# Attention scores of two heads: from two stacked products on 128 rows of TensorE to three products on 64 rows each, both heads issued together

## The chip, the cores and the metric

The kernel runs on all 8 cores of one Trainium2 chip. Each core runs the same program on its own share of the data, and no core exchanges anything with another. The metric is the device time of the slowest core, in microseconds (us), as the median of several runs. Lower is better.

A core has engines that run in parallel, each through its own list of instructions in order: PE (TensorE: matmuls and transposes into PSUM; the loading of the stationary operand is shown as PEld), DVE (VectorE), ACT (ScalarE), POOL (GpSimd) and SP (SyncE, which here only issues DMAs). They are held together by semaphores that the kernel sets by hand.

## What is computed

One layer: attention with a residual and a layer norm, then a mixture of 16 experts with top 2 routing plus a shared expert, again with a residual and a layer norm. The change touches attention alone:

```python
# x: (4, 1024, 128); 16 heads of width 64
q = einsum('bse,hde->bhsd', x, Wq) + bq      # and k, v in the same way
scores = einsum('bhsd,bhtd->bhst', q, k) / 8
scores = where(causal, -inf, scores)
att = softmax(scores, axis=-1) / 8
z = einsum('bhst,bhtd->bhsd', att, v)
z.reshape(b, s, h * dh) @ proj
```

Core 2b + i works on batch b and on heads 8i to 8i + 7, over all 1024 tokens. Because of the way in which the reference reshapes z, these eight heads give half of the batch's output rows, so that each core finishes 512 rows by itself.

## The kernel before

**Tiling.** The eight heads of a core are four pairs (NPAIR = 4, index n). The two heads of a pair (h = 0 and 1) lie on partitions 0 to 63 and 64 to 127. The 1024 query rows are 8 tiles of 128 (QT = 8, index qt). A step g = 8n + qt is one row tile of one pair; a turn is one head of one step, turn = 2g + h, and there are 64 turns. By causality, tile qt has scores of width w = (qt + 1) x 128, so that the work grows from tile 0 to tile 7 and starts again with the next pair.

**A turn.** On PE: `scores(g, h)` (L481) writes 128 x w scores into `ps_s[:, h]` (two PSUM banks per head) and adds the causal mask to the last 128 columns by one more matmul (identity times mask, bf16, L508). DVE takes the row maxima (`maxima`, L812), ACT the exponentials with their row sums (`exponentials`, L712, which reads the scores from PSUM; a second short instruction reads the sum), DVE the reciprocal of the sum (L817), POOL multiplies (L338). Four turns later (T_LAG = 4) PE transposes the probabilities block by block (L522) and ACT and DVE copy the transposed blocks to SBUF (L688, L690). PE multiplies them with v (`weighted_values`, L540) in three parts per two steps, in three turns of every four. In fixed turns PE also does one of the shared uses of the bank `ps_m`: the q and k projections of the next pair (`project`, turns 7, 9, 11, 15 of pair 0 and 3, 7, 13, 15 of pairs 1 and 2), the projection out (`project_out`, turn 11 of a pair), a transpose and the gate. What they make is taken by ACT (`take_hi`, L703) and by DVE, one turn after the turn in which PE made it (`take_lo`, L796; `first_moments`, L825 to L829), and `first_norm` (L833) follows in turn 14.

**Precision.** q and k are kept as a high and a low part, both in fp32r: hi + lo. A score is the sum of the products hi x hi, hi x lo and lo x hi. With 64 rows per head, half of the array's 128 rows would be idle, so the kernel stacks: SP copies by DMA the parts into `q2[n % 2]` and `k2[n % 2]` such that one head's k2 holds k hi above k lo, and two matmuls over 128 rows (i = 0, 1) give the products. Only the first four tiles of pair 0 (`g < DIRECT`, DIRECT = 4) use three products on the 64 rows of `qk`, one head after the other, since the copies are not there yet. The copies are 60 DMAs (28 for q, 32 for k, L296 and L298), and PE waits for them by `stacked[0]` before tile 0 and `stacked[1]` before tile 4 of a pair.

**What sets the order.** Everything is written out by hand. The lines on which this case turns are, in `scores(g, h)`:

```python
at_least(pe, exp_done, 2 * g + h - 1)
...
nc.tensor.matmul(score_cols(g, h)[:, c0:c1], q2[n % 2][:, h, i, tile], k2[n % 2][:, h, c0:c1], ...)
```

`exp_done` counts exponentials. So head h of step g needs the exponential of the same head of step g - 1 (which has read the bank that is now written over), and no more. PE then does in each turn `scores`, `transposes(turn - 4)`, the part of `weighted_values`, and the shared use. DVE does in each turn `maxima`, `copy_probs(turn - 4)`, `reciprocals(turn - 1)`, then what the turn before left in `ps_m`. ACT does `copy_probs(turn - 4)`, `exponentials`, then `take_hi` or `take_z`. After the turns, PE goes on with the experts (`gate_up`).

## Time and profile before

| | |
|---|---|
| median of 3 runs | 201.41 us (200.7 to 201.87) |
| the profiled execution, first to last instruction of the slowest core | 200.2 us |
| spans of the eight cores | 197.2 to 200.2 us |
| PE busy (matmuls) | 184.0 us, 92% of the span |
| DVE, ACT, POOL busy | 118.9, 106.0, 81.0 us |

The profile's page gives for each engine its busy time, groups of instructions by line with their mean duration, and what ended the idle time before them. Matmuls overlap in their records, since the next one enters the array while the last one drains: a group's busy time divided by its count is not the time from one start to the next. That time is read from the timeline, where each row begins with its start and its length.

### The profile page before, as it was taken

The page shows a single profiled execution, that of the slowest core. Times are in us where ns is not written, and L with a number is a line of the kernel's source. Part 1 is how long each engine was busy: PE and PEld are TensorE (multiplying, and loading weights), DVE is VectorE, ACT ScalarE, POOL GpSimd, SP SyncE. Part 2 cuts the span into 40 slices and gives each one's busy share as a digit, 9 for nine tenths or more (in the row PEclk, how much of TensorE's full clock was granted, in tenths as well). Part 3 has the DMA queues.
Part 4 walks back from the last instruction along what each step waited for, and adds up shares of the span by engine and source line. Part 5 has one row for each costly group of instructions (what it writes and reads, how often), then busy time and mean ns, then how long its engine had stood idle before and what let it go on. Part 6 is the DMA issues. An engine that isn't in the chain of part 4 may idle for free.

```text
span 200.2 us, 4499 instructions; the slowest of 8 cores (197.2 to 200.2 us)
## 1 busy us (share of the span) xinstructions
PE 184.0 (92%) x1228; PEld 132.8 (66%) x1228; DVE 118.9 (59%) x316; ACT 106.0 (53%) x242; POOL 81.0 (40%) x120
## 2 busy tenths in 40 slices
PE   6399999999999999999999999989989999977790
PEld 2175667676756867675786766658657778978580
DVE  0438877855547568563756957476871436426663
ACT  0543467777646766775667666455786322063200
POOL 4483424345353442513255286986782000100032
PEclk9999999999999999999999999999999999996997
DMA  4879970861926940291693039160000032000010
GB/s 118 231 245 202 224 225 10 177 141 35 224 60 106 216 101 3 50 226 43 116 221 89 0 65 227 25 108 3 2 0 0 3 58 51 2 0 0 0 29 26
DMA packets 18583, 18.32 MB, mean 92 GB/s; under 512 B 9984, under 2 KB 11904, under 8 KB 18560
## 3 DMA queue, kind: packets, MB, share of 16 engines
q1 hardware_dynamic: 18272, 17.77, 39.0%
q10 hardware_dynamic: 288, 0.27, 0.4%
q8 instruction: 11, 0.18, 0.4%
q14 instruction: 12, 0.10, 0.2%
HBM read 4.14 MB, written 0.26 MB: 22 GB/s over the span
## 4 chain that ended last, share of the span: by engine, by line
PE 85%; issue 4%; DVE 3%; ACT 3%; DMA 2%; POOL 0%; SPq 0%; POOLq 0%; DVEq 0%; ACTq 0%
PE ps_s L504 19%; PE ps_z L540 19%; PE ps_t L522 16%; PE ps_s L442 9%; PE ps_m L442 6%; PE ps_t L626 4%; PE ps_m L552 4%; PE ps_s L508 2%; DMA raw<-xT 2%; PE ps_z L442 1%; PE ps_s L458 1%; PE ps_s L609 1%; PE ps_t L458 1%; PE ps_z L609 1%; ACT bv L742 1%
## 5 line engine op out<-in xcount | busy, mean ns | idle before, releaser
L338 POOL TENSOR_SCALAR probs<-probs,rinv 128x128 f32<-128x128 f32 (+7 forms) x64 | 47.7, 746 | 66.5 <-DVE rinv L817 66.5
L812 DVE TENSOR_REDUCE negmax<-ps_s 128x1 f32<-128x128 f32 (+7 forms) x64 | 48.4, 755 | 33.2 <-PE ps_s L508 32.8
L712 ACT ACTIVATE probs<-ps_s,negmax 128x128 f32<-128x128 f32 (+7 forms) x64 | 47.6, 743 | 24.2 <-DVE negmax L812 23.4
L504 PE MATMUL ps_s<-k,q 128*128 128x512 f32 (+3 forms) x176 | 45.4, 369 | 0.9 <-ACT probs L712 0.7
L522 PE MATMUL ps_t<-ident,probs 128*128 128x128 f32 x288 | 42.8, 275 | 0.8 <-ACT pt L688 0.6
L540 PE MATMUL ps_z<-pt,v 128*64 128x256 f32 (+1 forms) x320 | 40.2, 371 | 0.6 <-DVE pt L690 0.4
L504 PEld LDWEIGHTS ps_s<-k,q 128*128 128x128 f32 x176 | 28.5, 189 | 14.2 <-issue 11.4
L688 ACT COPY pt<-ps_t 128x512 f32<-128x512 f32 (+3 forms) x48 | 25.5, 531 | 22.8 <-PE ps_t L522 22.6
L522 PEld LDWEIGHTS ps_t<-ident,probs 128*128 128x128 f32 x288 | 30.8, 141 | 2.0 <-issue 1.5
L690 DVE COPY pt<-ps_t 128x128 f32<-128x128 f32 (+3 forms) x48 | 23.3, 485 | 8.4 <-PE ps_t L522 8.3
L540 PEld LDWEIGHTS ps_z<-pt,v 128*64 128x64 f32 x320 | 19.9, 136 | 12.4 <-issue 6.8
L442 PE MATMUL ps_s<-xn,split 128*128 128x256 f32 x108 | 17.3, 310 | 2.3 <-DVE probs L910 2.3
L409 POOL TENSOR_TENSOR veps<-mv,epst 128x1 f32<-128x1 f32 x8 | 1.5, 190 | 42.0 <-DVE mv L829 21.1
L442 PEld LDWEIGHTS ps_s<-xn,split 128*128 128x128 f32 x108 | 15.0, 208 | 3.5 <-issue 2.8
L442 PE MATMUL ps_m<-split 128*128 128x512 f32 x48 | 15.2, 424 | 0.0
L508 PE MATMUL ps_s<-maskb,identb 128*128 128x128 bf16 x64 | 14.7, 230 | 0.0
L508 PEld LDWEIGHTS ps_s<-maskb,identb 128*128 128x128 bf16 x64 | 6.1, 95 | 10.5 <-issue 9.1
L712 ACT ACTIVATION_READ_ACCUMULATOR probs<-ps_s,negmax 128x1 f32 x64 | 12.5, 195 | 0.0
L817 DVE RECIPROCAL rinv<-rowsum 128x1 f32<-128x1 f32 x64 | 9.8, 153 | 0.0
L742 ACT ACTIVATE bv<-ps_s 128x256 f32<-128x256 f32 x12 | 4.6, 384 | 8.8 <-PE ps_s L442 8.3
L442 PEld LDWEIGHTS ps_m<-split 128*128 128x128 f32 x48 | 7.9, 190 | 1.8 <-issue 1.2
L910 DVE TENSOR_TENSOR raw<-bv,ps_s 128x256 f32<-128x256 f32 x6 | 2.5, 421 | 9.6 <-ACT bv L742 9.6
(116 smaller groups left out, 187.9 us busy)
## 6 DMA issues: line engine op xcount, KB each, us to landing
q<-qk SPq DMA_DIRECT2D x28, 256.0 KB, 3.8
k<-qk SPq DMA_DIRECT2D x32, 128.0 KB, 3.6
zs<-zt SPq DMA_DIRECT2D x16, 128.0 KB, 3.0
raw<-w_gate_up SPq DMA_DIRECT2D x2, 512.0 KB, 5.6
pw<-proj SPq DMA_DIRECT2D x1, 512.0 KB, 8.4
wd<-w_down SPq DMA_DIRECT2D x1, 512.0 KB, 7.9
raw<-w_qk SPq DMA_DIRECT2D x1, 384.0 KB, 7.4
raw<-xT ACTq DMA_DIRECT2D x1, 256.0 KB, 2.8
```

The source lines that it names most:

```text
L338: nc.gpsimd.tensor_scalar(row, row, rinv[:, h, g % RING:g % RING + 1], SCALE, ALU.mult, ALU.mult).then_inc(probs_done, 1)
L442: last = nc.tensor.matmul(bank, a[x], b[y], start=i == 0, stop=i == 2 and not open_end)
L504: nc.tensor.matmul(score_cols(g, h)[:, c0:c1], q2[n % 2][:, h, i, tile], k2[n % 2][:, h, c0:c1], start=i == 0, stop=i == 1 and c1 < w)
L508: nc.tensor.matmul(score_cols(g, h)[:, w - P:w], identb[:, :], maskb[:, :], start=False, stop=True).then_inc(scores_done, 1)
L522: last = nc.tensor.transpose(ps_t[:, u % 2, (kt - k0) * P:(kt - k0 + 1) * P], probs[:, h, g % RING, kt * P:(kt + 1) * P], ident[:, :])
L540: last = nc.tensor.matmul(ps_z[h * DH:(h + 1) * DH, i0 * P:2 * P], v[:, kt, cols], pt[:, h, gm % 2, kt, i0:2, :].rearrange("p i q -> p (i ...
L552: last = nc.tensor.matmul(ps_m[:, 0:E], zs[:, q].rearrange("p h r -> p (h r)"), pw[:, q, :], start=q == 0, stop=q == HP - 1)
L688: nc.scalar.copy(dst, src).then_inc(evac_act, 1)
L690: nc.vector.tensor_copy(dst, src).then_inc(evac_dve, 1)
L712: nc.scalar.activation(probs[:, h, g % RING, 0:w], score_cols(g, h), ACT.Exp, bias=negmax[:, h, g % RING:g % RING + 1], accum_out=rowsum[: ...
L812: nc.vector.tensor_reduce(negmax[:, h, g % RING:g % RING + 1], score_cols(g, h), AX.X, ALU.max, negate=True).then_inc(max_done, 1)
L817: nc.vector.reciprocal(rinv[:, h, g % RING:g % RING + 1], rowsum[:, h, g % RING:g % RING + 1]).then_inc(rinv_done, 1)
```

## The change

`scores(g, h)` becomes `scores(g)`, called in the even turns: it issues both heads of a step, alternating head 0 and head 1 matmul by matmul. Each head uses its own 64 partitions of `qk`, for all three products. The stacked copies, their DMAs and their semaphores are gone; `qk` itself is now doubled by pair (`qk[:, n % 2]`). The mask, too, is added on 64 rows: two matmuls per head, with a second copy of identity and mask whose halves are swapped, so that head 0 stays on rows 0 to 63 and head 1 on rows 64 to 127. In tiles 0 to 3 the scores of odd steps use the second bank of a head; tiles 0 and 4 to 7 wait until both exponentials of the step before are done.

```diff
-                def scores(g, h):
+                def scores(g):
                     n, qt = divmod(g, QT)
                     w = (qt + 1) * P
-                    rows = slice(h * DH, (h + 1) * DH)
+                    hi, lo = qk[:, n % 2, 0], qk[:, n % 2, 1]
                     tile = slice(qt * P, (qt + 1) * P)
-
-                    at_least(pe, exp_done, 2 * g + h - 1)
+                    heads = [slice(0, DH), slice(DH, P)]
+
+                    at_least(pe, exp_done, 2 * g if qt == 0 or qt >= HALF else 2 * g - 2)
+                    if qt == 0:
+                        pe.wait_ge(m_freed, M_OF["qk", n, 1] + 1)
+                    elif qt == HALF:
+                        pe.wait_ge(m_freed, M_OF["qk", n, 3] + 1)
+                    for c0 in range(0, w, BANK):
+                        c1 = min(c0 + BANK, w)
+                        for i, (x, y) in enumerate(((hi, hi), (hi, lo), (lo, hi))):
+                            for h in range(2):
+                                nc.tensor.matmul(score_cols(g, h)[:, c0:c1], x[heads[h], 0, tile],
+                                                 y[heads[h], 1, c0:c1], start=i == 0, stop=i == 2 and c1 < w)
                     if g == 0:
-
-                        pe.wait_ge(m_freed, M_OF["qk", 0, 1] + 1)
-                    elif n > 0 and qt == 0:
-                        pe.wait_ge(stacked[0], stacked_by(n, 0))
-                    elif qt == DIRECT:
-                        if n == 0:
-                            pe.wait_ge(stacked[0], stacked_by(n, 0))
-                        pe.wait_ge(stacked[1], stacked_by(n, 1))
-                    if g < DIRECT:
-                        three_products(score_cols(g, h), [x[rows, 0, tile] for x in (qk_hi, qk_lo)],
-                                       [x[rows, 1, 0:w] for x in (qk_hi, qk_lo)], open_end=True)
-                    else:
-                        for i in range(2):
-                            for c0 in range(0, w, BANK):
-                                c1 = min(c0 + BANK, w)
-                                nc.tensor.matmul(score_cols(g, h)[:, c0:c1], q2[n % 2][:, h, i, tile],
-                                                 k2[n % 2][:, h, c0:c1], start=i == 0, stop=i == 1 and c1 < w)
-                    if g == 0 and h == 0:
                         pe.wait_ge(consts, 1)
-                    nc.tensor.matmul(score_cols(g, h)[:, w - P:w], identb[:, :], maskb[:, :], start=False,
-                                     stop=True).then_inc(scores_done, 1)
+                    for swap in range(2):
+                        for h in range(2):
+                            last = nc.tensor.matmul(score_cols(g, h)[:, w - P:w], identb[heads[h], swap, :],
+                                                    maskb[heads[h], swap, :], start=False, stop=swap == 1)
+                            if swap == 1:
+                                last.then_inc(scores_done, 1)
...
-                    if turn < TURNS:
-                        scores(*divmod(turn, 2))
+                    if turn < TURNS and turn % 2 == 0:
+                        scores(turn // 2)
...
-                    if n > 0 and which == 0:
-                        act.wait_ge(stacked[chunk], stacked_by(n - 1, chunk))
-                    nc.scalar.activation(qk_hi[:, which, cols], qk_bank(n, j), ACT.Identity,
+                    if n > 1 and which == 0:
+                        act.wait_ge(scores_done, 2 * QT * (n - 1))
+                    nc.scalar.activation(qk[:, n % 2, 0, which, cols], qk_bank(n, j), ACT.Identity,
                                          bias=bias).then_inc(m_hi, 1)
```

How PE's list changes at the widest tile (step 23: pair 2, tile 7). In these rows k,q are the stacked copies, qk the plain halves. Before, the two heads of the step and the first head of the next one:

```order
L504 MATMUL ps_s<-k,q 128x512 [waits exp_done]
L504 MATMUL ps_s<-k,q 128x512 x3
L508 MATMUL ps_s<-maskb,identb 128x128
L522 MATMUL ps_t<-ident,probs 128x128 [waits probs_done,evac_act]
L522 MATMUL ps_t<-ident,probs 128x128 x3
L522 MATMUL ps_t<-ident,probs 128x128 [waits evac_dve]
L522 MATMUL ps_t<-ident,probs 128x128
L540 MATMUL ps_z<-pt,v 64x256 x2
L540 MATMUL ps_z<-pt,v 64x128 x2
L504 MATMUL ps_s<-k,q 128x512 [waits exp_done]
L504 MATMUL ps_s<-k,q 128x512 x3
L508 MATMUL ps_s<-maskb,identb 128x128
```

and now, where L477 are the products, L483 the mask, L499 the transposes, L517 the product with v and L422 the projection of the next pair:

```order
L477 MATMUL ps_s<-qk 128x512 [waits exp_done]
L477 MATMUL ps_s<-qk 128x512 x11
L483 MATMUL ps_s<-maskb,identb 128x128 x4
L499 MATMUL ps_t<-ident,probs 128x128 [waits probs_done,evac_act]
L499 MATMUL ps_t<-ident,probs 128x128 x3
L499 MATMUL ps_t<-ident,probs 128x128 [waits evac_dve]
L499 MATMUL ps_t<-ident,probs 128x128
L517 MATMUL ps_z<-pt,v 64x256 x2
L517 MATMUL ps_z<-pt,v 64x128 x2
L499 MATMUL ps_t<-ident,probs 128x128 [waits probs_done,evac_act]
```

Eight products and two mask matmuls per step have become twelve and four, and the second head's have moved ahead of the first head's transposes: between this block and the next step's there are only the transposes of two turns, the products with v and the shared use.

The same for the end of this step and the start of the next one on PE, before:

```order
L442 MATMUL ps_m<-split 128x512 [waits m_freed]
L442 MATMUL ps_m<-split 128x512 x2
L504 MATMUL ps_s<-k,q 128x128 [waits exp_done,stacked_first]
L504 MATMUL ps_s<-k,q 128x128
L508 MATMUL ps_s<-maskb,identb 128x128
```

and now:

```order
L422 MATMUL ps_m<-split 128x512 [waits m_freed]
L422 MATMUL ps_m<-split 128x512 x2
L477 MATMUL ps_s<-qk 128x128 [waits exp_done,m_freed]
L477 MATMUL ps_s<-qk 128x128 x5
L483 MATMUL ps_s<-maskb,identb 128x128 x4
```

The wait on the stacked copy has gone. The wait on `exp_done` bears the same name and another count: before it asked for the exponential of head 0 of step 23, and now for both heads'. The lists of DVE and ACT keep their instructions and their order. SP's list loses its 60 copies and keeps the loads, the moves of z and the stores.

## Rows read from the trace of the kernel before

**Rows 1.** Page: busy us (share of span) of each engine.
```profile
PE 184.0 (92%) x1228; PEld 132.8 (66%) x1228; DVE 118.9 (59%) x316; ACT 106.0 (53%) x242; POOL 81.0 (40%) x120
```

**Rows 2.** Page, costliest groups: busy, mean ns, idle before and its releaser.
```profile
L504 PE MATMUL ps_s<-k,q 128*128 128x512 f32 (+3 forms) x176 | 45.4, 369 | 0.9 <-ACT probs L712 0.7
```

**Rows 3.** Timeline of PE, pair 0: first scores of tile 3, of the next pair.
```profile
24.06 0.96 PE L442 MATMUL ps_s<-qk 64*128 64x512 f32 x3
...
44.99 0.33 PE L504 MATMUL ps_s<-k,q 128*128 128x128 f32 x2
```

**Rows 4.** Timeline of PE, pair 2: first scores of tiles 3, 4 and 6.
```profile
92.30 0.73 PE L504 MATMUL ps_s<-k,q 128*128 128x512 f32 x2
...
96.06 0.79 PE L504 MATMUL ps_s<-k,q 128*128 128x512 f32 x4
...
103.87 1.05 PE L504 MATMUL ps_s<-k,q 128*128 128x512 f32 x4
```

**Rows 5.** Timeline of PE, pair 2, tile 7, up to the next pair's first scores.
```profile
109.09 1.09 PE L504 MATMUL ps_s<-k,q 128*128 128x512 f32 x4
110.03 0.23 PE L508 MATMUL ps_s<-maskb,identb 128*128 128x128 bf16 x1
110.09 0.83 PE L522 MATMUL ps_t<-ident,probs 128*128 128x128 f32 x6
110.85 0.87 PE L540 MATMUL ps_z<-pt,v 128*64 128x256 f32 x8
111.65 1.19 PE L504 MATMUL ps_s<-k,q 128*128 128x512 f32 x4
112.69 0.23 PE L508 MATMUL ps_s<-maskb,identb 128*128 128x128 bf16 x1
112.75 0.83 PE L522 MATMUL ps_t<-ident,probs 128*128 128x128 f32 x6
113.34 0.94 PE L442 MATMUL ps_m<-split 128*128 128x512 f32 x3
114.11 0.34 PE L504 MATMUL ps_s<-k,q 128*128 128x128 f32 x2
```

**Rows 6.** Timeline of PE, pair 3: first scores of tile 3 and of tile 7.
```profile
126.88 0.73 PE L504 MATMUL ps_s<-k,q 128*128 128x512 f32 x2
...
142.88 1.19 PE L504 MATMUL ps_s<-k,q 128*128 128x512 f32 x4
```

**Rows 7.** Timeline of DVE, pair 2: end of tile 6, then tile 7.
```profile
106.38 0.28 DVE L825 TENSOR_TENSOR x1pre<-ps_m,x_rows 128x128 f32<-128x128 f32 x1
...
107.34 1.09 DVE L812 TENSOR_REDUCE negmax<-ps_s 128x1 f32<-128x896 f32 x1
...
110.36 1.22 DVE L812 TENSOR_REDUCE negmax<-ps_s 128x1 f32<-128x1024 f32 x1 [1.66 <-PE ps_s L508]
111.50 0.41 DVE L690 COPY pt<-ps_t 128x256 f32<-128x256 f32 x1
...
111.90 0.73 DVE L796 SCALAR_TENSOR_TENSOR qk<-ps_m,bqs,qk 128x512 fp32r<-128x512 f32 x1
112.55 0.73 DVE L833 TENSOR_SCALAR x<-x1pre,mv,rstd 128x128 f32<-128x128 f32 x1
113.19 1.21 DVE L812 TENSOR_REDUCE negmax<-ps_s 128x1 f32<-128x1024 f32 x1
```

**Rows 8.** Timeline of ACT, pair 2, tile 7, second head.
```profile
114.56 1.11 ACT L712 ACTIVATE probs<-ps_s,negmax 128x1024 f32<-128x1024 f32 x1 [0.46 <-DVE negmax L812]
115.57 0.19 ACT L712 ACTIVATION_READ_ACCUMULATOR probs<-ps_s,negmax 128x1 f32 x1
```

**Rows 9.** Groups by form: busy, mean ns, idle before.
```profile
L712 ACT ACTIVATE probs<-ps_s,negmax 128x512 f32<-128x512 f32 x8 | 5.5, 687 | 5.5 <-DVE negmax L812 5.5
```

**Rows 10.** Clock: PE timeline, then us, PE, PEld, DVE, ACT, POOL busy, PEclk, DMA.
```profile
181.18 4.53 PE L442 MATMUL ps_s<-xn,split 128*128 128x256 f32 x24 [2.29 <-DVE probs L910]
...
181.00:184.40 3.40, 3.23 (x15) 3.26 (x16) 2.20 (x15) 0.61 (x3) 0.00 (x0) 0.50 0.00 0
```

More of the change, by code:

```diff
@@ L49 @@
 RING = 3
-DIRECT = QT // 2
+HALF = QT // 2
 T_LAG = 4
@@ L150, in layer @@
         wd = sb("wd", [P, NT, E])
-        qk = sb("qk", [P, 2, 2, S], F32R)
-        qk_hi, qk_lo = qk[:, 0], qk[:, 1]
-        q2 = [sb(f"q2{i}", [P, 2, 2, S], F32R) for i in range(2)]
-        k2 = [sb(f"k2{i}", [P, 2, S], F32R) for i in range(2)]
+        qk = sb("qk", [P, 2, 2, 2, S], F32R)
         v = sb("v", [P, QT, HCOLS])
@@ L166, in layer @@
         ident = sb("ident", [P, P])
[L167 to L168 removed]
+        identb = sb("identb", [P, 2, P], BF16)
+        maskb = sb("maskb", [P, 2, P], BF16)
         zeros = sb("zeros", [P, BANK], BF16)
@@ L243, in score_cols @@
         def score_cols(g, h):
-            return ps_s[:, h, 0:(g % QT + 1) * P]
+            first = (g % 2) * BANK if g % QT < HALF else 0
+            return ps_s[:, h, first:first + (g % QT + 1) * P]
         def qk_bank(n, j):
@@ L285, in _ @@
                 sp.dma_start(wd[:, ROUTED, :], d["ws_down"]).then_inc(late_in, 16)
-                def stack(n, chunk):
-                    sp.wait_ge(m_freed, M_OF["qk", n, 2 * chunk + 1] + 1)
-                    cols = slice(chunk * BANK, (chunk + 1) * BANK)
-                    for h in range(2):
-                        own = slice(h * DH, (h + 1) * DH)
-                        for half in range(2):
-                            to = slice(half * DH, (half + 1) * DH)
-                            if n > 0 or chunk > 0:
-                                sp.dma_start(q2[n % 2][to, h, :, cols].bitcast(F32), qk[own, :, 0, cols].bitcast(F32)
-                                             ).then_inc(stacked[chunk], 16)
-                            sp.dma_start(k2[n % 2][to, h, cols].bitcast(F32), qk[own, half, 1, cols].bitcast(F32)
-                                         ).then_inc(stacked[chunk], 16)
-                stack(0, 0)
-                stack(0, 1)
                 sp.wait_ge(wv_split, 1)
@@ L511, in transposes @@
+                    if g == 0:
+                        pe.wait_ge(consts, 1)
+                    for swap in range(2):
+                        for h in range(2):
[3 more added lines that the diff above has]
+                                last.then_inc(scores_done, 1)
                 def transposes(g, h):
@@ L795, in take_lo @@
                     bias = bqs[:, n:n + 1] if which == 0 else bqk[:, 1, n:n + 1]
-                    nc.vector.scalar_tensor_tensor(out=qk_lo[:, which, cols], in0=qk_bank(n, j), scalar=bias,
-                                                   in1=qk_hi[:, which, cols].bitcast(F32), op0=ALU.add,
+                    nc.vector.scalar_tensor_tensor(out=qk[:, n % 2, 1, which, cols], in0=qk_bank(n, j), scalar=bias,
+                                                   in1=qk[:, n % 2, 0, which, cols].bitcast(F32), op0=ALU.add,
                                                    op1=ALU.subtract).then_inc(m_freed, 1)
```

27 lines of the change are left out of this document (13 added, 14 removed).

## The prediction

> **What bounds the kernel now.** I read the page's busy times first: PE is busy for 92% of the span, DVE and ACT for little over half [rows 1]. Then what PE waits for: of all its scores, 0.9 us of waiting in the whole run, 0.7 of it for an exponential [rows 2]. So PE's own list is the bound, and the way from scores over maximum to exponential lies beside it. Then the timeline of one wide step, tile 7 of pair 2, for what a step takes and in what order [rows 5]: head 0's scores start at 109.09, head 1's at 111.65, the next step's at 114.11. The step takes 5.02 us. Last, what DVE and ACT do with these scores [rows 7, 8]. Head 0's maximum starts at 110.36, while PE is at other work, and the exponential of head 1 is over at 115.76, which is 1.65 us after the next step's scores have begun. That is allowed, since they ask for head 0's exponential only. This overlap is the one thing that the change takes away.
>
> **The scores themselves.** Four products of 512 columns and the step to the mask take 0.94 us (109.09 to 110.03), 0.235 each; after a change in how the array is split (from the 64-column products with v) they take 1.04 (111.65 to 112.69), 0.1 more. The mask takes 0.065 [rows 5]. So tile 7 now costs 0.94 + 1.04 + 2 x 0.065 = 2.11 us for its two heads. If the two 64-row halves run together, a pair of products costs what one costs: 6 pairs x 0.235 = 1.4, two pairs of masks 0.13, 0.1 on entry and 0.1 on leaving the halves: 1.73, or 0.38 less. By the same count, with 0.12 for 256 columns, 0.175 for 384 and 0.11 for 128 (a load of 128 columns: six transposes in 0.59 us before the projection [rows 5]), tiles 0 to 7 change by +0.08, -0.12, -0.08, -0.25, -0.11, -0.37, -0.38 and -0.38, in sum -1.6 us per pair. Against it: leaving one split for another costs 0.1 each time. Six transposes take 0.76 until the products with v and 0.59 until the projection [rows 5]; I round the 0.17 down to 0.1 by the two times above. The entry was paid already where products with v come ahead, in odd steps; even steps pay it anew, 4 x 0.1. So PE's list gets shorter by 1.2 us per pair. In pair 0, tiles 0 to 3 ran three products one head after the other, 0.96 us for one head of tile 3 with its drain [rows 3]; there I take 2.0 us off for tiles 0 to 2 (about 0.6 per step of PE's time, of which most is PE-bound). Alone that gives 7 us less.
>
> That the halves run together no row of before shows, as no two neighbours there use different rows. The bounds are two: together (0.235 for a pair) or one after the other (0.47). What is nearest is the products with v, which alternate between column halves: 8 of them take 0.80 until the next scores, 0.1 of it for the change [rows 5], 0.09 per record of up to 256 columns. That is no faster than one after the other would be at the rate of the scores, but it is another data type, so it decides little. I take together. A sentence apart: the Trainium skill, TensorE: Matmul & The Clock Gate, Part 3 (Packing small matmuls), says that matmuls on different row groups run concurrently; by it the sum above holds, without it 23 us are added (rival 2).
>
> **The wait that is added.** Tiles 4 to 7 and tile 0 now wait until both exponentials of the step before are done. Behind that wait on PE stand all later transposes and products. The chain from one step's first score to the next one's, for tile 7 of pairs 1 and 2, in order: last mask starts after 0.1 + 1.4 + 0.07 = 1.57; to the maximum's start 0.33 (110.03 to 110.36); maximum of head 0 1.14 (to 111.50); copy and reciprocal 0.40 (to 111.90); `take_lo` 0.65; `first_norm` 0.64 (to 113.19); maximum of head 1 1.21; hand-over 0.16 (114.40 to 114.56); exponential and its sum 1.20 (to 115.76) [rows 5, 7, 8]; hand-over to PE 0.3, an estimate from the 0.33 above. Sum 7.60 us. PE's other work in the step (5.02 - 2.11 = 2.9 us) fits in the 6 us behind the scores, so all of it is hidden and the chain is the step: 7.60 against 5.02.
>
> The same for the others, with maxima and exponentials shorter by 0.13 and 0.11 per 128 columns (maxima 1.22 and 1.09 us at 1024 and 896 columns; exponentials 1.11 at 1024 and 0.69 at 512) [rows 7, 8, 9]:
> Tile 6: scores 1.40, 0.33, 1.01, copy and reciprocal 0.27, `first_moments` 0.96 (106.38 to 107.34), 1.09, 0.16, 1.10, 0.3: 6.62.
> Tile 5: 1.22, 0.33, 0.88, 0.07, 0.96, 0.16, 0.99, 0.3: 4.91, and some 0.25 more as ACT still has head 0's exponential and `take_z`: 5.15.
> Tile 4: 1.20, 0.33, 0.74, 0.07, `take_lo` 0.65, 0.82, 0.16, 0.88, 0.3: 5.15.
> Tile 3: 0.87, 0.33, 0.61, 0.07, 0.69, 0.16, 0.78, 0.3: 3.81.
> Tiles 0 to 2 wait for the step before the last one, whose exponentials are over: no chain, and with the entry about +0.1 us in all.
> Tiles 3 to 7 sum to 28.3, against 114.11 - 92.30 = 21.8 now [rows 4, 5] (tiles 4 and 5 together 10.3 against 7.8, tile 6 6.6 against 5.2): **+6.5 us** in each of pairs 1 and 2.
> Pair 0: `take_lo` stands in tiles 4, 5 and 6, and taking v in tile 3: 4.7, 5.15, 5.6, 6.3, 6.6, sum 28.35 against 44.99 - 24.06 = 20.93 [rows 3]: +7.4, less the 2.0 from above: **+5.4**.
> Pair 3 (no projections on PE or `take_lo`, but the gate's small operations on DVE): tiles 3 to 6 4.0, 4.65, 5.2, 6.85, sum 20.7 against 142.88 - 126.88 = 16.0 [rows 6]: +4.7; tile 7 is followed by the experts, which wait for both exponentials already, -0.2: **+4.5**.
> Attention in sum: 5.4 + 6.5 + 6.5 + 4.5 + 0.2 = +23.1 us.
>
> A rule that speaks against this change, in sentences that the sum doesn't need: the Trainium skill, TensorEngine Tiling (Array Packing), PSUM Bottleneck, says that packing speeds up TensorE and not the reading of PSUM, which may then become the bottleneck. The trace agrees: the two maxima and one exponential of tile 7, 3.5 us, are as long as ever. By the packing alone the time would be 7 us less, by this rule it is bound by the readers.
>
> **What costs nothing.** The 60 copies and SP's waits go; PE waited for them nowhere that the rows show, so no gain. The added work on POOL for mask and identity is a handful of operations before its first input has come. The added waits on `m_freed` are for q and k parts that are done turns before. `take_hi`'s new wait has been met long ago.
>
> **The clock.** After PE had idled 2.29 us (to 181.18), the granted clock in 181.0 to 184.4 was 0.50 of full, 1.2 instead of 2.4 GHz [rows 10]. Tile 7 of pairs 1 and 2 will leave PE idle for about 7.60 - 1.73 - 2.9 = 3 us, tile 4 for some 2. Bounds: no fall, or six falls of 3.4 us at half speed in which PE is the bound (1.7 us each). I take one, +1.7.
>
> **Sum.** 200.2 + 23.1 + 1.7 = 225.0 for the span; the profiled execution's span is 1.2 under the median of 201.41, so 226.2. Forecast: **226 us**, slower.
>
> **Rivals.**
> 1. The exponentials keep up, and PE stays the bound: the packing's 7 us come off, 194.5. For it: DVE and ACT are busy for 59% and 53% only. Against it: what decides is not their load but whether 6.0 us (7.60 - 1.57) fit behind tile 7's scores, where PE has 2.9 us of work. It would need both heads' chains to overlap as they do now. Chance 0.05. This is the one on the other side.
> 2. The change doesn't do what it says: the halves stream one after the other. Then 36 blocks of 128 columns per pair, three products, cost once more 0.053 us each: 5.8 per pair, 23 in all, and all of it is in the chain or on PE: 249. For it: the products with v show no gain from alternating. Against it: nothing in the rows. Chance 0.13.
> 3. The halves stream together and their weight loads do not: 0.22 instead of 0.11 to 0.12 for pairs of 128 and 256 columns, 0.22 for 384. That is 1.6 us per pair, 6.4 in all: 232. Chance 0.12.
> 4. DVE's extras (`take_lo`, `first_moments`, `first_norm`, about 9 us in all) mostly don't land between the two maxima: 217. DVE's order is fixed by hand, so little speaks for it. Chance 0.07.
> The forecast itself has 0.63, with 218 to 235 as its own range (no fall of the clock to six, and 0.1 us per hand-over either way over 19 chains).
>
> The range of 214 to 242 takes in the forecast and rivals 3 and 4 and leaves out 1 and 2, some 0.18. Faster by over 0.5% (about what a measurement of this kernel can tell): 0.05, rival 1. Within 0.5%: 0.02, where the chain would have to take back just the gain. Slower: 0.93.
>
> **What would show it.** Scores: the twelve products and first masks of tile 7 take 1.5 us, and two heads' products start together (rivals 2 and 3: 2.9, or 0.2 per small pair). Chain: tile 7 of pairs 1 and 2 takes 7.6 us from first score to first score, tile 4 about 5.2, tiles 1 and 2 about 4 as now; PE's scores wait for the exponential some 20 times, 2 to 3 us at most, where now it is 0.7 us in all; PE's share falls from 92% to about 77%. DVE's maximum of head 1 starts 2.8 us after head 0's in tile 7 of pair 2, with the same four operations between. The clock: one or two stretches at half within attention. Wrong would be the whole argument if PE's scores showed no wait for the exponentials, or if the tiles 4 to 7 were as long as before.

## The result, and the profile after

| | before | after |
|---|---|---|
| median | 201.41 us | 228.61 us (227.98 to 228.9, 4 runs) |
| ratio | | 1.132, 95% interval 1.128 to 1.137 |
| span of the profiled execution, slowest core | 200.2 us | 226.9 us (cores 223.7 to 226.9) |
| PE busy | 184.0 us, 92% | 186.7 us, 82% |
| granted clock of PE, by core | 0.980 to 0.995 | 0.942 to 0.967 |

The changed kernel is 27 us slower; 226 had been forecast. First the page: busy time of each engine, the granted clock in 40 slices (tenths of full speed; a 6 or 7 among the nines is a slice with a stretch at half speed), the shares of the chain that ended last, and the costliest groups (busy, mean ns, idle before and its releaser).

```profile
PE 186.7 (82%) x1380; PEld 132.8 (59%) x1380; DVE 116.5 (51%) x316; ACT 105.7 (47%) x242; POOL 81.9 (36%) x125
...
PEclk9999999996999999699979996999996999999998
...
PE 63%; DVE 12%; issue 11%; ACT 9%; DMA 2%; DVEq 0%; POOL 0%; ACTq 0%; SPq 0%; POOLq 0%
...
L477 PE MATMUL ps_s<-qk 64*128 64x512 f32 (+3 forms) x288 | 35.0, 364 | 22.7 <-ACT probs L689 22.7
```

The last row answers to [rows 2]: PE's scores waited 0.7 us for exponentials in the whole run, now 22.7. The table of waits (us in total, times, longest us) has the same:

```profile
DVE negmax L789 <- PE ps_s L483: 55.2, 29, 3.1
...
PE ps_s L477 <- ACT probs L689: 22.7, 18, 2.3
```

It also shows the other end of the loop: DVE's maxima wait 55.2 us for scores. The two wait for each other in turn.

The same step as in [rows 5], tile 7 of pair 2, in the timeline of PE (start us, length us, count, and in brackets the idle time before and its releaser):

```profile
128.10 1.67 PE L477 MATMUL ps_s<-qk 64*128 64x512 f32 x12 [1.13 <-ACT probs L689]
129.57 0.33 PE L483 MATMUL ps_s<-maskb,identb 64*128 64x128 bf16 x4
129.83 0.87 PE L499 MATMUL ps_t<-ident,probs 128*128 128x128 f32 x6
130.63 0.87 PE L517 MATMUL ps_z<-pt,v 128*64 128x256 f32 x8
131.43 0.87 PE L499 MATMUL ps_t<-ident,probs 128*128 128x128 f32 x6
132.38 0.93 PE L422 MATMUL ps_m<-split 128*128 128x512 f32 x3
135.61 0.55 PE L477 MATMUL ps_s<-qk 64*128 64x128 f32 x6 [2.29 <-ACT probs L689]
...
137.30 1.98 PE L517 MATMUL ps_z<-pt,v 128*64 128x256 f32 x8
139.21 1.49 PE L499 MATMUL ps_t<-ident,probs 128*128 128x128 f32 x7
...
141.91 0.62 PE L477 MATMUL ps_s<-qk 64*128 64x256 f32 x6
```

Twelve products take 1.47 us until the first mask, where eight took 0.94 + 1.04 before. The halves do run together. PE is done with the step at 133.3, and its next scores start at 135.61: 7.51 us after 128.10, against 5.02. (The last rows are those of the next step, tile 0; experiment 4 comes back to them.) DVE and ACT in the same step, the answer to [rows 7, 8]; first DVE, then ACT:

```profile
129.96 1.23 DVE L789 TENSOR_REDUCE negmax<-ps_s 128x1 f32<-128x1024 f32 x1 [2.98 <-PE ps_s L483]
131.10 0.41 DVE L667 COPY pt<-ps_t 128x256 f32<-128x256 f32 x1
131.43 0.15 DVE L794 RECIPROCAL rinv<-rowsum 128x1 f32<-128x1 f32 x1
131.50 0.73 DVE L773 SCALAR_TENSOR_TENSOR qk<-ps_m,bqs,qk 128x512 fp32r<-128x512 f32 x1
132.15 0.73 DVE L810 TENSOR_SCALAR x<-x1pre,mv,rstd 128x128 f32<-128x128 f32 x1
132.79 1.21 DVE L789 TENSOR_REDUCE negmax<-ps_s 128x1 f32<-128x1024 f32 x1
```

```profile
134.15 1.11 ACT L689 ACTIVATE probs<-ps_s,negmax 128x1024 f32<-128x1024 f32 x1 [0.87 <-DVE negmax L789]
135.16 0.19 ACT L689 ACTIVATION_READ_ACCUMULATOR probs<-ps_s,negmax 128x1 f32 x1
```

From 129.96 on this is one unbroken chain: maximum, four other operations of DVE, maximum, exponential, and 0.26 us after the end of its sum (135.35) the next scores. Last, the clock. Five stretches of attention on this core, all at half speed (columns as in [rows 10]):

```profile
51.50:54.90 3.40, 3.40 (x17) 2.12 (x15) 1.47 (x4) 1.07 (x4) 1.12 (x1) 0.51 0.00 0
...
92.50:95.90 3.40, 3.40 (x22) 2.22 (x19) 1.47 (x4) 0.94 (x3) 0.35 (x1) 0.50 0.00 0
116.40:119.80 3.40, 3.40 (x24) 2.53 (x21) 1.88 (x3) 1.42 (x4) 0.80 (x1) 0.50 0.01 2
136.90:140.30 3.40, 3.40 (x16) 1.94 (x15) 1.48 (x4) 0.95 (x3) 1.93 (x2) 0.50 0.00 0
171.00:174.40 3.40, 3.40 (x22) 2.15 (x18) 2.17 (x7) 1.40 (x2) 0.25 (x1) 0.50 0.00 0
```

Each begins 0.4 to 1.5 us after a score for which PE had waited 1.6 to 2.3 us, and PE is busy all through it. Not every such wait has one: tile 5 of pair 1 came after 2.13 us and kept full speed. On the core shown of the kernel before, none fell within attention. Its one among the experts, behind a wait of 2.29 us in [rows 10], is gone, though the wait is the same; there the 24 products took 4.53 us, and now 3.13:

```profile
209.14 3.13 PE L422 MATMUL ps_s<-xn,split 128*128 128x256 f32 x24 [2.29 <-DVE probs L887]
```

**Where the 26.7 us of span are**, from the first scores of each pair (before: 14.05, 44.99, 79.48, 114.11, tile 7 of pair 3 at 142.88, end 200.2; after: 14.14, 50.07, 92.08, 135.61, 169.71, 226.9). The clock's part is the length of a step with a fall less that of the same step without one (tile 0: 6.05, 6.29 and 6.30 us, against 4.46 in pair 1 and 4.72 in pairs 2 and 3, which they take in experiment 4, where none of them has a fall; tile 5 of pair 2: 6.20 against 4.97 in pair 1). The other cores agree: tile 0 of pair 3 takes 6.28 to 6.34 us on all eight, each with a fall there, and tile 0 of pair 2 takes 4.72 on the one core without a fall in it.

| stretch | longer by | of it clock | rest | forecast without clock |
|---|---|---|---|---|
| pair 0 | 4.99 | 0 | 5.0 | 5.4 |
| pair 1 | 7.52 | 1.6 | 5.9 | 6.5 |
| pair 2 | 8.90 | 2.8 | 6.1 | 6.5 |
| pair 3, tiles 0 to 6 | 5.33 | 1.6 | 3.7 | 4.7 |
| tiles 0 to 2 of all, in the rows above | | | | 0.2 |
| ahead of pair 0; from tile 7 of pair 3 on | 0.09; -0.13 | about 0, see below | 0.0 | -0.2 |
| sum | 26.7 | 6.0 | 20.7 | 23.1 |

The 6.0 us are those of four falls. The fifth, in tile 7 of pair 3, lies in the row of the end, where two things nearly cancel: from the first scores of this tile to the experts' first product it is 8.95 us instead of 7.83, and the experts' 24 products above are 1.4 us shorter for want of a fall.

### The profile page after: what moved, and what is told of

Its sections match the earlier page's. It is cut to its first block, busy times and chain, and to the rows that moved or that the text cites. A ratio compares the mean times of both kernels' runs of the same rounds, so it can differ in the third digit from the quotient of the medians.

```text
span 226.9 us, 4699 instructions; the slowest of 8 cores (223.7 to 226.9 us)
## 1 busy us (share of the span) xinstructions
PE 186.7 (82%) x1380; PEld 132.8 (59%) x1380; DVE 116.5 (51%) x316; ACT 105.7 (47%) x242; POOL 81.9 (36%) x125
## 2 busy tenths in 40 slices
DMA packets 11991, 6.79 MB, mean 30 GB/s; under 512 B 9024, under 2 KB 10944, under 8 KB 11968
## 4 chain that ended last, share of the span: by engine, by line
PE 63%; DVE 12%; issue 11%; ACT 9%; DMA 2%; DVEq 0%; POOL 0%; ACTq 0%; SPq 0%; POOLq 0%
PE ps_s L477 15%; PE ps_z L517 14%; PE ps_t L499 14%; ACT probs L689 7%; DVE negmax L789 6%; PE ps_s L422 5%; PE ps_t L603 4%; DMA raw<-xT 2%; PE ps_s L483 2%; PE ps_m L422 2%; PE ps_m L529 2%; PE ps_z L422 2%; PE ps_s L438 1%; DVE qk L773 1%; PE ps_s L586 1%
## 5 line engine op out<-in xcount | busy, mean ns | idle before, releaser
L789 DVE TENSOR_REDUCE negmax<-ps_s 128x1 f32<-128x128 f32 (+7 forms) x64 | 48.1, 752 | 55.2 <-PE ps_s L483 55.2
L477 PE MATMUL ps_s<-qk 64*128 64x512 f32 (+3 forms) x288 | 35.0, 364 | 22.7 <-ACT probs L689 22.7
L499 PE MATMUL ps_t<-ident,probs 128*128 128x128 f32 x288 | 48.1, 300 | 1.3 <-ACT pt L665 1.3
L477 PEld LDWEIGHTS ps_s<-qk 64*128 64x128 f32 x288 | 25.5, 185 | 34.7 <-issue 33.4
L517 PE MATMUL ps_z<-pt,v 128*64 128x256 f32 (+1 forms) x320 | 43.5, 395 | 0.4 <-DVE pt L667 0.4
L499 PEld LDWEIGHTS ps_t<-ident,probs 128*128 128x128 f32 x288 | 33.7, 150 | 12.9 <-issue 9.8
L517 PEld LDWEIGHTS ps_z<-pt,v 128*64 128x64 f32 x320 | 21.0, 145 | 13.9 <-issue 8.5
L422 PE MATMUL ps_s<-xn,split 128*128 128x256 f32 x108 | 15.9, 292 | 2.3 <-DVE probs L887 2.3
L422 PE MATMUL ps_m<-split 128*128 128x512 f32 x48 | 15.0, 421 | 1.9 <-DVE v L785 1.0
L422 PEld LDWEIGHTS ps_s<-xn,split 128*128 128x128 f32 x108 | 13.6, 188 | 3.6 <-issue 2.8
L422 PEld LDWEIGHTS ps_m<-split 128*128 128x128 f32 x48 | 7.9, 189 | 5.1 <-issue 4.2
L483 PE MATMUL ps_s<-maskb,identb 64*128 64x128 bf16 x128 | 10.2, 230 | 0.0
L529 PE MATMUL ps_m<-pw,zs 128*128 128x128 f32 x64 | 8.0, 278 | 0.0
L702 ACT COPY zt<-ps_z 128x256 f32<-128x256 f32 x16 | 5.9, 370 | 4.3 <-PE ps_z L517 3.8
```

Of the source, the lines that this page charges most:

```text
L422: last = nc.tensor.matmul(bank, a[x], b[y], start=i == 0, stop=i == 2 and not open_end)
L477: nc.tensor.matmul(score_cols(g, h)[:, c0:c1], x[heads[h], 0, tile], y[heads[h], 1, c0:c1], start=i == 0, stop=i == 2 and c1 < w)
L483: last = nc.tensor.matmul(score_cols(g, h)[:, w - P:w], identb[heads[h], swap, :], maskb[heads[h], swap, :], start=False, stop=swap == 1)
L499: last = nc.tensor.transpose(ps_t[:, u % 2, (kt - k0) * P:(kt - k0 + 1) * P], probs[:, h, g % RING, kt * P:(kt + 1) * P], ident[:, :])
L517: last = nc.tensor.matmul(ps_z[h * DH:(h + 1) * DH, i0 * P:2 * P], v[:, kt, cols], pt[:, h, gm % 2, kt, i0:2, :].rearrange("p i q -> p (i ...
L529: last = nc.tensor.matmul(ps_m[:, 0:E], zs[:, q].rearrange("p h r -> p (h r)"), pw[:, q, :], start=q == 0, stop=q == HP - 1)
```

## The experiments

The theory: both heads' scores go out together and wait for both exponentials of the step before, so that a chain of two maxima and an exponential lies open between one step's scores and the next; it sets the step, and PE's idling brings half-clock stretches on top. Rival causes: the three products on half the rows cost PE too much, or the added wait (and not the halves) is all there is to it, or the halves overlap only because they alternate. Each run compares with the kernel before on the same chip.

### 1. Own rows, but one head per turn

The changed kernel, with head and turn as before: each head's three products alone, and the old wait for the same head's exponential.

```diff
-                    at_least(pe, exp_done, 2 * g if qt == 0 or qt >= HALF else 2 * g - 2)
+                    at_least(pe, exp_done, 2 * g + h - 1)
...
-                            for h in range(2):
-                                nc.tensor.matmul(score_cols(g, h)[:, c0:c1], x[heads[h], 0, tile],
+                            nc.tensor.matmul(score_cols(g, h)[:, c0:c1], x[heads[h], 0, tile],
...
-                    if turn < TURNS and turn % 2 == 0:
-                        scores(turn // 2)
+                    if turn < TURNS:
+                        scores(*divmod(turn, 2))
```

> The 64-row halves without the added wait: three products per head on its own 64 rows, one head per turn as in the kernel before, each head waiting for its own exponential only. Theory (the wait on both exponentials costs the time, the halves save some): PE is the bound again, its waits for exponentials fall from 22.7 us to under 1.5 us, but nothing runs side by side, so a head of tile 7 takes 1.7 us instead of 1.0, in sum about 7 us more per pair than the kernel before: 222 to 230 us, with PE over 90% busy. Rival (64-row products and the changes of the array's split are slow in themselves, the wait is harmless): PE's waits don't matter, this has more changes of split than the changed kernel, and comes out clearly above it, over 235 us.

230.5 us, ratio 1.141 (1.136 to 1.146), at the upper end of what the theory gave (222 to 230). The page's busy times, and PE's timeline for tile 7 of pair 2:

```profile
PE 214.9 (94%) x1380; PEld 152.7 (67%) x1380; DVE 119.0 (52%) x316; ACT 107.0 (47%) x242; POOL 82.6 (36%) x125
```

```profile
129.97 1.66 PE L476 MATMUL ps_s<-qk 64*128 64x512 f32 x6
131.47 0.28 PE L481 MATMUL ps_s<-maskb,identb 64*128 64x128 bf16 x2
```

Six products of one head take 1.50 us until their mask. In the changed kernel twelve take 1.47. So the concurrency of the halves is all but complete, and is worth 1.5 us of products in this step. Here no score waits for an exponential and the clock stays at 0.98 or more, yet the time is as long as the changed kernel's (their intervals overlap): taking the halves one at a time costs PE as much as issuing them together costs by the chain.

### 2. The added wait without the halves

The kernel before, with its stacked products; both heads in the even turn, alternate banks in tiles 0 to 3, and the wait for both exponentials.

```diff
-                    at_least(pe, exp_done, 2 * g + h - 1)
+                    at_least(pe, exp_done, 2 * g if qt == 0 or qt >= DIRECT else 2 * g - 2)
...
-                    if turn < TURNS:
-                        scores(*divmod(turn, 2))
+                    if turn < TURNS and turn % 2 == 0:
+                        for h in range(2):
+                            scores(turn // 2, h)
```

> The added wait without the halves: the kernel before with its two stacked products and its copies, but both heads issued in the even turn and waiting as the changed kernel does. Theory: the chain of scores, two maxima and an exponential is the step again in tiles 4 to 7. Head 0's scores of tile 7 are done after 1.0 instead of 1.6 us, so the chain is 0.6 us shorter there (6.9 instead of 7.5 us) and 0.3 to 0.5 in tiles 4 to 6: 219 to 223 us, PE waiting 15 to 22 us for exponentials. Rival (the halves are what costs): the time stays at 200 to 203 us.

232.1 us, ratio 1.153 (1.147 to 1.158). The rival with 200 to 203 is out: the grouping and its wait alone, with the stacked products kept, cost 30 us, the whole of the loss and a little more. But the 219 to 223 missed by 9 us or more. I had counted on a head start: head 0's scores are complete after the first half of the block, so its maximum can begin earlier. It does, and nothing comes of it. DVE in tile 7 of pair 2, whose scores started at 129.08:

```profile
130.43 1.22 DVE L814 TENSOR_REDUCE negmax<-ps_s 128x1 f32<-128x1024 f32 x1 [2.47 <-PE ps_s L509]
132.22 0.42 DVE L692 COPY pt<-ps_t 128x256 f32<-128x256 f32 x1 [0.57 <-PE ps_t L523]
...
133.92 1.21 DVE L814 TENSOR_REDUCE negmax<-ps_s 128x1 f32<-128x1024 f32 x1
```

The maximum starts 1.35 us after the scores (1.86 in the changed kernel) and then DVE's next operation, the copy of transposed blocks, waits 0.57 us, because PE transposes only after both heads' scores. Head 1's maximum starts 4.84 us after the scores, against 4.69. The chain hangs on the last of two things, and I had followed only one of them. The step is 7.66 us, against 7.51.

### 3. The halves without alternation

The changed kernel, head 0's products all ahead of head 1's in PE's list, masks behind both.

```diff
-                    for c0 in range(0, w, BANK):
-                        c1 = min(c0 + BANK, w)
-                        for i, (x, y) in enumerate(((hi, hi), (hi, lo), (lo, hi))):
-                            for h in range(2):
+                    for h in range(2):
+                        for c0 in range(0, w, BANK):
+                            c1 = min(c0 + BANK, w)
+                            for i, (x, y) in enumerate(((hi, hi), (hi, lo), (lo, hi))):
```

> The changed kernel with head 0's products all ahead of head 1's (same instructions, masks still at the end), so that neighbours use the same rows. Theory (in the changed kernel the halves run together): the scores of tile 7 take 3.0 us instead of 1.57 to the last mask, its step 8.9 instead of 7.5 us, and about 5.8 us come on top per pair: 246 to 253 us. Rival (the halves stream one after the other anyway): no difference, 228 to 230 us.

246.5 us, ratio 1.222 (1.212 to 1.232). The number was met, the reason given for it was not. PE in tile 7 of pair 2:

```profile
141.82 1.74 PE L477 MATMUL ps_s<-qk 64*128 64x512 f32 x10 [1.09 <-ACT probs L689]
143.28 0.28 PE L483 MATMUL ps_s<-maskb,identb 64*128 64x128 bf16 x2
143.40 0.62 PE L477 MATMUL ps_s<-qk 64*128 64x512 f32 x2
143.86 0.28 PE L483 MATMUL ps_s<-maskb,identb 64*128 64x128 bf16 x2
...
149.85 0.41 PE L477 MATMUL ps_s<-qk 64*128 64x128 f32 x3 [2.30 <-ACT probs L689]
```

Twelve products in turn would take 3.0 us. From the first product to the last mask it is 2.04 (1.58 in the changed kernel), and two masks start ahead of two products that stand ahead of them in the list. The records of the single matmuls say how: head 0's start at 141.816, 142.123 and 142.352, and at 142.359 head 1's first one starts, with three of head 0's still to come (142.586, 142.821, 143.046). So the two halves overlap by themselves; alternating them in the list only saves head 1's late start, 0.54 us. The step is 8.03 us where 7.51 were; tiles 4 to 6 without a fall are longer by 0.5 too. Four such per pair are some 8 us in all. The other 10 or so of the 18 us above the changed kernel I put down to the clock, as a remainder: it was 0.889 of full on this core, against 0.960. Equal steps on two cores bear this out: tile 7 of pair 0 took 9.68 us here, with a fall, and 7.07 on core 3, without. Among its stretches of half speed (columns as above) was one of over 9 us in which PE was never idle:

```profile
30.00:33.00 3.00, 3.00 (x12) 1.69 (x10) 2.31 (x6) 2.15 (x5) 1.19 (x2) 0.50 0.00 0
33.00:36.00 3.00, 3.00 (x13) 2.12 (x13) 0.00 (x0) 0.69 (x1) 0.30 (x1) 0.50 0.00 0
36.00:39.00 3.00, 3.00 (x17) 2.05 (x16) 1.92 (x4) 0.79 (x2) 0.69 (x1) 0.50 0.00 0
```

Why the clock stayed low through a busy stretch here, I can't say from these runs.

### 4. More work for PE, to keep the clock

The changed kernel, with 12 transposes more, repeats of the ones that are there, in the second turn of each tile 4 and of each tile 7, 96 in all. They stand where PE would idle.

```diff
-                        for kt in range(k0, k1):
+                        times = {QT - 3: 3, 2: 5}.get(g % QT, 1) if h == 1 else 1
+                        for kt in [k for _ in range(times) for k in range(k0, k1)]:
```

> The changed kernel with more work for PE: in the second turn of tile 7 each transpose is made three times, in that of tile 4 five times, 12 extra transposes of 0.11 us each, in the time in which PE waits for the exponential (2.3 and 2.1 us idle now). Theory with the clock (PE's idle stretches in tiles 4 and 7 are followed by stretches at half clock, which lengthen tiles 0 and 5 by 1.2 us each): the chains stay as they are, the falls of the clock go, tile 0 takes 5.0 instead of 6.3 us, in all 222 to 226 us, faster with more work. Rival (the clock costs nothing on this path): 228.6 us or up to 2 us more.

225.5 us, ratio 1.117 (1.113 to 1.121): 3.1 us *faster* than the changed kernel, with 96 matmuls more. The core shown has two falls within attention instead of five, both in a tile 7 (of pairs 0 and 3); it has two elsewhere, at 9.2 us ahead of attention and at 207.2 us among the experts. Tile 0 of pair 3, which in the changed kernel goes from 135.61 to 141.91:

```profile
133.14 0.55 PE L477 MATMUL ps_s<-qk 64*128 64x128 f32 x6 [1.31 <-ACT probs L690]
...
134.66 1.08 PE L518 MATMUL ps_z<-pt,v 128*64 128x256 f32 x8
135.67 0.98 PE L500 MATMUL ps_t<-ident,probs 128*128 128x128 f32 x7
...
137.86 0.39 PE L477 MATMUL ps_s<-qk 64*128 64x256 f32 x2
```

PE idled 1.31 us ahead of this step instead of 2.29, and the step takes 4.72 us instead of 6.30; the first eight products with v take 1.01 until the next row instead of 1.91 (137.30 to 139.21). So the clock's part of the loss is real and at least 3 us, and filling PE's idle time takes part of it away.

### 5. Both maxima ahead of DVE's other work

The changed kernel; DVE takes both maxima of a step one after the other, and its copy, reciprocal and shared operations behind them.

```diff
-                    if turn < TURNS:
-                        maxima(*divmod(turn, 2))
+                    if turn < TURNS and turn % 2 == 0:
+                        maxima(turn // 2, 0)
+                        maxima(turn // 2, 1)
```

> The changed kernel with one change on DVE: in an even turn it takes both heads' maxima one after the other, and the copies, reciprocals, take_lo, first_moments and first_norm come behind them. PE is untouched. Theory (the chain sets the time, and 9 us of DVE's other work lie in it): tile 7 of pairs 1 and 2 takes 6.4 instead of 7.5 us (ACT is then next), tile 6 5.8 instead of 6.4, tile 4 4.4 instead of 4.9, in sum 217 to 223 us. Rival (the chain's DVE extras would be waited for somewhere else, by the transposes or by ps_m): 227 us or more.

216.8 us, ratio 1.074 (1.069 to 1.078), in the range that the theory gave: 11.8 us of the 27 come back without touching PE. DVE in tile 7 of pair 2, whose scores started at 120.41:

```profile
122.31 2.36 DVE L789 TENSOR_REDUCE negmax<-ps_s 128x1 f32<-128x1024 f32 x2 [2.37 <-PE ps_s L483]
124.58 0.41 DVE L667 COPY pt<-ps_t 128x256 f32<-128x256 f32 x1
```

The second maximum starts 3.04 us after the scores instead of 4.69, and the next scores after 6.59 instead of 7.51. It isn't 1.65 less: the second exponential now waits for ACT, where the first one (1.1), its sum and two copies stand ahead of it; it starts at 5.11 instead of 6.05. Tile 4 falls from 4.90 to 4.22 us, tile 6 from about 6.4 to 5.8, and tile 0 is 4.73 in pair 2 and 4.47 in pair 1, without a fall. Tile 0 of pair 3 has one on this core and takes 6.34, though PE had waited little before it, three times in the 6.6 us of the step ahead (0.74, 0.31 and 0.20 us).

This shows the chain: moving four operations of DVE, which were no cost in the kernel before, is worth 12 us. Not all of it is the chain's. Step by step, each taken from a core without a fall in it, attention up to tile 6 of pair 3 is some 7 us shorter (1.3, 2.2, 2.2 and 1.2 by pair); most of the rest goes with the clock, which fell once within attention on the core shown, and five times in the changed kernel.

### 6. The exponential ahead of ACT's copy

The kernel of experiment 5; ACT takes its exponential first in each turn, then the copy of transposed blocks.

```diff
-                    if turn >= T_LAG:
-                        copy_probs(act, True, *divmod(turn - T_LAG, 2))
                     if turn < TURNS:
                         exponentials(*divmod(turn, 2))
+                    if turn >= T_LAG:
+                        copy_probs(act, True, *divmod(turn - T_LAG, 2))
```

> As the run before with both maxima together, and on ACT the exponential of a turn ahead of that turn's copy of transposed blocks. Theory: exponential 1 of tile 7 follows exponential 0 directly, the chain is scores, one maximum, two exponentials or two maxima and one exponential, tile 7 5.8 us and tile 6 5.2: 212 to 219 us. It stays well above the kernel before, since 4.2 us of maxima and exponential behind 1.6 us of scores still are longer than PE's other 2.9 us. Rival (late copies make PE wait in the transposes): 219 us or more, with PE's waits for copies up from 1.3 us to 5 or more.

225.6 us, ratio 1.116 (1.110 to 1.122): 8.8 us slower than experiment 5, where 212 to 219 had been forecast. The rival came true. PE in tile 6 of pair 2:

```profile
118.81 1.49 PE L477 MATMUL ps_s<-qk 64*128 64x512 f32 x12 [0.65 <-ACT probs L689]
...
121.05 0.65 PE L517 MATMUL ps_z<-pt,v 128*64 128x256 f32 x4
123.46 0.73 PE L499 MATMUL ps_t<-ident,probs 128*128 128x128 f32 x5 [1.76 <-ACT pt L665]
```

And the table of waits:

```profile
PE ps_t L499 <- ACT pt L665: 14.8, 9, 1.8
```

PE's transposes now wait for the bank that ACT's copy frees. The tile takes 6.80 us, where it was 5.84. Which of copy and exponential ACT takes first does matter, and the copy is the one that must not be late.

### 7. The halves where they add no wait

The kernel before, with the alternating halves in tiles 0 to 3 of pair 0 alone. There it used three products already, and with two banks in turn no step needs the exponentials of the one just before.

```diff
+                def first_scores(g):
...
+                    at_least(pe, exp_done, 2 * g - 2)
...
+                    for i, (x, y) in enumerate(((qk_hi, qk_hi), (qk_hi, qk_lo), (qk_lo, qk_hi))):
+                        for h in range(2):
+                            nc.tensor.matmul(score_cols(g, h), x[heads[h], 0, tile], y[heads[h], 1, 0:w],
+                                             start=i == 0, stop=False)
...
-                    if turn < TURNS:
+                    if turn < 2 * DIRECT:
+                        if turn % 2 == 0:
+                            first_scores(turn // 2)
+                    elif turn < TURNS:
                         scores(*divmod(turn, 2))
```

> The kernel before with the halves issued together only in tiles 0 to 3 of pair 0, where no stacked copies exist, where the scores of neighbouring steps can use different banks, and where therefore no wait on both exponentials of the step before is needed. Everything else as before. Theory (the halves save time where the wait is not added): the changed kernel reached tile 3 of pair 0 1.6 us earlier than the kernel before, tile 3 itself gives another 0.8: 198.8 to 200.2 us, 0.6 to 1.3% under the kernel before. Rival (tile 4 then waits for the stacked copies, or DVE's taking of v is the bound there): 201 to 202 us, no difference.

199.8 us, ratio 0.991 (0.987 to 0.994): faster than the kernel before by 1.3 to 2.6 us by that interval, and so than both. PE's first scores of tiles 0 and 4, and the two waits ahead of the latter:

```profile
13.20 0.55 PE L522 MATMUL ps_s<-qk 64*128 64x128 f32 x6 [0.31 <-DVE qk L821]
...
24.55 0.93 PE L453 MATMUL ps_m<-split 128*128 128x512 f32 x3 [0.83 <-DVE v L833]
26.10 0.87 PE L508 MATMUL ps_s<-k,q 128*128 128x512 f32 x4 [0.62 <-DMA k<-qk]
```

Tiles 0 to 3 take 12.90 us. In the kernel before they took 13.88 (14.05 to 27.93). Two waits are new, and eat part of the gain: 0.83 us for DVE's v, and 0.62 us for the stacked copies, which aren't there yet when PE comes earlier. So the range was met, but not as expected: tiles 0 to 2 gave 1.9 us, and tile 3, which was to give another 0.8, takes 4.76 us instead of 3.87. The rest of the gain in the time isn't accounted for on this core; its first scores start 0.85 us earlier, which varies by more than that between cores.

### 8. Stacked products, both heads together, both maxima together

Experiment 2 with the edit of experiment 5: if the head start was lost only on DVE's copy, it should count now.

```diff
-                    if turn < TURNS:
-                        maxima(*divmod(turn, 2))
+                    if turn < TURNS and turn % 2 == 0:
+                        maxima(turn // 2, 0)
+                        maxima(turn // 2, 1)
```

> The stacked products with both heads in the even turn and the added wait, and on DVE both maxima one after the other (the second and the fifth run's edits together). Theory for the miss of the second run (its head start of 0.55 us in the first maximum was lost because DVE's copy between the maxima waits for transposes that PE makes only after both heads' scores): with no copy between, the head start counts, tile 7 of pairs 1 and 2 takes 6.0 us instead of the 6.6 of the fifth run, tiles 4 to 6 some 0.4 less each, against 4 to 5 us more where PE is the bound: 211 to 216 us, at or under the fifth run's 216.8. Rival (the head start is worth nothing in any order): 220 us or more, as the second run was 3.5 above the changed kernel.

220.1 us, ratio 1.093 (1.087 to 1.098): 12 us under experiment 2, as experiment 5 is 12 under the changed kernel, but 4 above the 216 that the theory allowed, and where the rival (a head start is worth nothing in any order, 220 or more) had put it. DVE, then ACT, in tile 7 of pair 2 (scores at 121.86):

```profile
123.20 2.36 DVE L814 TENSOR_REDUCE negmax<-ps_s 128x1 f32<-128x1024 f32 x2 [2.32 <-PE ps_s L509]
```

```profile
124.75 0.59 ACT L690 COPY pt<-ps_t 128x512 f32<-128x512 f32 x1 [2.32 <-PE ps_t L523]
125.23 1.12 ACT L714 ACTIVATE probs<-ps_s,negmax 128x1024 f32<-128x1024 f32 x1
```

Head 0's maximum is done at 124.4, its exponential starts at 125.23: ACT's copy stands ahead of it and waits for transposes, which PE makes only after both heads' scores. The head start, rescued on DVE, is lost on ACT. The step is 6.68 us, against 6.59 in experiment 5.

## Why the prediction was right, and where it wasn't

- **The bound.** Right in kind. PE's 92% became 82% (forecast about 77%, too low by 5 points), and scores wait for exponentials 18 times, 2.3 us at most (forecast some 20, 2 to 3).
- **The halves run together.** Right. The last mask of tile 7 starts 1.57 to 1.58 us after the first product in pairs 0 to 2, forecast 1.57; two heads' first products start at 128.098 and 128.101, and experiment 1 has 1.50 us for one head alone. Rival 2 is out, and rival 3 with it: pairs of 128, 256, 384 and 512 columns bring the last masks of tiles 0 to 3 at 0.46, 0.53, 0.71 and 0.89 us; with weight loads one after the other the first would be some 0.3 later. (Rival 2's price was a little low by the rows: at 0.235 us for 512 columns it is 6.3 us per pair, not 5.8.) The overlap agrees with what the Trainium skill, TensorE: Matmul & The Clock Gate, Part 3 (Packing small matmuls), says of matmuls on different row groups.
- **The chain.** Right in its members and nearly so in size: tile 7 of pairs 1 and 2 took 7.51 us, forecast 7.60, with the same four operations between the maxima, which start 2.83 us apart (forecast 2.8). The others: tile 6 6.41 (6.62), tile 5 4.97 (5.15), tile 4 4.90 (5.15), tile 3 4.11 (3.81). In the last one head 1's exponential waits for ACT, which is at head 0's and a copy of zt, not for its maximum, which is done 0.5 us ahead of it; I had left that out. Experiments 2 and 5 show it by its effect: the grouping with its wait makes the loss even without the halves, and taking four operations of DVE out of the middle gives 12 us back, some 7 of them by shorter steps without a fall. Rival 1 (the exponentials keep up) and rival 4 (the extras lie elsewhere) are out.
- **Tiles 0 to 2 of pair 0.** 8.33 us against 10.0, -1.7 where I took -2.0.
- **What failed: the clock's term.** I had one fall, +1.7 us; the bounds were none and six. There were five within attention on the slowest core; the steps of four of them are longer by 6.0 us, and the fifth is made up for by the fall among the experts that did not come again. The row that I used told of a wait of 2.29 us; the chain made long waits in two places of each later pair (1.64, 2.29 and 2.29 us ahead of tile 0, 2.13, 2.13 and 1.59 ahead of tile 5). I had worked out these idle times myself, 3 us behind tile 7 and 2 behind tile 4, and should have counted one place per pair at least.
- **What hid it.** All but the clock came out 2.4 us below the forecast (20.7 against 23.1): tiles 4 to 6 were about 0.2 us shorter than forecast, tile 7 0.1, and tiles 0 to 2 of pairs 1 to 3 gave up to 0.35 us per pair where I had counted nothing or a little more. Clock +4.3 and the rest -2.4 leave 1.9 us in the span, 226.9 against 225.0. So the closeness of the total is in part luck.
- **The DMA traffic.** It fell from 18.32 to 6.79 MB, and nothing came of it, as forecast. The Trainium skill, TensorEngine Tiling (Array Packing), PSUM Bottleneck, says that packing leaves the reading of PSUM as it was; the maxima (1.23 and 1.21 us) and the exponential (1.11) are as long as in [rows 7, 8], and make up 3.6 of the step's 7.51 us. But DVE is busy for 51% of the span and ACT for 47%: what costs is that they work one after the other, with DVE's other operations between, and not their load.

Open is what the loss would be with a steady clock. 6.0 us come from comparing steps, and experiment 4 got back 3.1 with two falls left and its own transposes to pay for. Open too is what else, beside a wait, brings a fall on.

## What to carry to other kernels

Where two streams each write over one set of banks again and again, their stagger (one is read while the other is written) can be worth more than the engine time that merging them saves; here the time grew by 27 us, although PE's list was to get 7 us shorter by the prediction's estimate. Before merging them, write out the chain from one step's first write to the next one's and compare it with the work that is left to hide it. In that chain every operation that a queue holds between two members counts in full, and its start is the later of all that it and the operations ahead of it wait for, so an early result for one member gains nothing while a copy ahead of the next one waits for the same engine's later work. Use packing where banks alternate, and put both readers of a step next to each other (experiment 5). How much the packing gives depends on what it replaces: against three products per head one after the other it gained 1% (experiment 7), against the stacked products, tiles 0 to 2 of pairs 1 to 3 got shorter by 0.04 to 0.35 us per pair, clock apart.

## What the runs showed of the hardware

- Matmuls on the two 64-row halves of the array overlap in full: pairs of 512 columns follow one another in 0.235 us, as single ones do. This doesn't need them to alternate. In experiment 3, a matmul on rows 64 to 127 started at 142.359 ahead of three on rows 0 to 63 that stood before it in the list, and head 0's masks ahead of two products of head 1. Which head a record belongs to is read from the spacing of the starts; that masks start ahead of products is plain from their lines. The signal came no sooner: head 0's last mask started at 143.35, but its maximum only at 144.20, 0.27 us after head 1's last mask (143.93).
- In the changed kernel the granted clock fell to half after waits of 1.6 to 2.3 us, though not after every one, and each stretch within attention lasted about 3.4 us at half. In experiment 4, steps that followed waits of 0.8 and 1.3 us kept full speed. But a long wait isn't needed: in experiment 5 it fell with no wait over 0.74 us in the step ahead, and in experiment 3 it fell at 27.9 us, 1.0 us after a wait of 0.59 us (and another of 0.83 us before it), and then stayed at half for more than 9 us of unbroken work.
- More work made the kernel faster: 96 transposes of no use, 3.1 us less.
